# Second attention of a fused transformer layer, walked in pairs of steps on TensorE

## The edit

TensorE now walks the steps in pairs: both scores of the next pair, both value products of this pair, then the background labels of the pair. The planner of this stage counts in pairs too: its delays are halved, VectorE's work on a finished group is put into the list at once, the waits after a group (gap and the wait for the bank's own addition) are replaced by one ahead of a group, for the bank that it takes, and the rates of PACE_B are per pair. The other engines' programs follow: VectorE and SyncE normalize and turn the finished head pair ahead of the masks of the next pair, and take a pair's background one place later. The scores, exponentials, masks and value products themselves are the same. Left out of the diff below is only GpSimd's loop over the labels, which is changed in the same way.

```diff
@@ -180,6 +180,7 @@
         self.o_at = {}
         self.turn_steps = 1
         self.dve, self.room, self.freed, self.gap = [], 0.0, set(), 1
+        self.pairs = False
 
     def put(self, *label):
         self.out.append(label)
@@ -189,6 +190,13 @@
 
     def vector(self, steps, cost, *label, then=None):
 
+        if self.pairs:
+            steps //= 2
+            if not steps:
+                self.put(*label)
+                if then:
+                    self.later(1, then)
+                return
         self.later(steps, lambda: self.dve.append((cost, label, then)))
 
     def step(self, rate, cap, room):
@@ -269,6 +277,43 @@
                     self.put("xload", b + 4)
             else:
                 self.turn_ln(b, i)
+
+    def bank_free(self):
+
+        j = self.take_bank()
+        before = self.group_bank[j][1]
+        while isinstance(before, int) and before not in self.freed:
+            yield 0
+        return j
+
+    def out_proj_b(self, b):
+        for hf in range(2):
+            j = yield from self.bank_free()
+            for c in range(NCH):
+                self.put("o_mm", b, hf, c, j)
+                yield 1
+            self.vector(0, 1, "o_add", b, hf, j, then=lambda j=j: self.freed.add(j))
+            self.vector(0, 1, "o_stat", b, hf, j, then=partial(self.stats_put, b, "b2", hf))
+
+    def ffn_b(self, b):
+        while (b, self.ln_at.get((b, "b2"))) not in self.turned:
+            yield 0
+        j = yield from self.bank_free()
+        self.l_at["b", b] = (self.n_lora, j)
+        self.n_lora += 1
+        for c in range(NCH):
+            self.put("l_mm", b, c, j)
+            yield 0.3
+        self.vector(0, 0.4, "l_cp", b, j, then=lambda j=j: self.freed.add(j))
+        for hf in range(2):
+            j = yield from self.bank_free()
+            self.f_at["b", b, hf] = j
+            for c in range(NCH):
+                self.put("f_mm", b, hf, c, j)
+                yield 1
+            self.put("f_end", b, hf, j)
+            self.vector(0, 1.1, "f_add", b, hf, j, then=lambda j=j, hf=hf: self.added(b, hf, j, False))
+            yield 1
 
     def turn_ln(self, b, i):
         self.put("ln_turn", b, i)
@@ -362,9 +407,9 @@
     def after_b(self, t):
         four = range(4 * t, 4 * t + 4)
         for b in four:
-            yield from self.out_proj(b, False)
+            yield from self.out_proj_b(b)
         for b in four:
-            yield from self.ffn(b, "b2", False)
+            yield from self.ffn_b(b)
 
 
 PREP_STEPS = range(-2, 62, 4)
@@ -388,7 +433,7 @@
 ROOM_LEAST = 0.2
 ANY = 1e9
 LAST_PAIR = 8
-PACE_B = (4.2, 3, 3, 3.4)
+PACE_B = (8, 6.4, 6.4, 6.6)
 
 
 def plan_background(blocks):
@@ -420,23 +465,25 @@
         step(("end_k", n), 1e9, 1e9)
         n += 1
     p.n_groups_a = len(p.group_bank)
-    p.gap = 1
+    p.gap = 0
     p.credit = 0.0
+    p.pairs = True
+    p.turn_steps = 4
     p.banks = [("pBb", "proj"), ("pBc", "proj")]
     p.gens = [p.project(behind, len(ahead))]
     p.made.update(ahead)
     nb = len(blocks)
-    for s in range(nb + 5):
-        if s >= 2 and s - 2 < nb:
-            t, c, j = blocks[s - 2]
+    for d in range(-1, nb // 2 + 2):
+        if d >= 2 and 2 * d - 3 < nb:
+            t, c, j = blocks[2 * d - 3]
             if j == 4 * t + 3 and c == HB // 2 - 1:
                 p.gens.append(p.after_b(t))
-        rate = PACE_B[blocks[min(s, nb - 1) if s >= 0 else 0][0]]
-        step(("b", s), rate, rate)
-        if s + 2 < nb:
-            t, c, j = blocks[s + 2]
+        rate = PACE_B[blocks[min(max(2 * d, 0), nb - 1)][0]]
+        step(("b", d), rate, rate)
+        if 2 * d + 4 < nb:
+            t, c, j = blocks[2 * d + 4]
             while t and not p.made.issuperset([("q", t, c)] + [("v", t, c // 4, tb) for tb in range(4)]):
-                step(("b", s), 8, 8)
+                step(("b", d), 8, 8)
     for k in range(4):
         p.banks.insert(0, (f"pS{k}", "exp"))
     n = 0
@@ -995,16 +1042,15 @@
         in_b[0] = 1
         pe.wait_ge(ro_w, qk_no["q", 0, HA - 1] + 1)
         pe.wait_ge(vone, 1)
-        for s in range(-2, NB + 5):
-            first = s >= 2 and s - 2 < NB and blocks[s - 2][2] == 0
-            if 0 <= s - 2 < NB and not first:
-                step_by(s - 2)
-            for label in work.get(("b", s), ()):
+        for d in range(-1, NB // 2 + 2):
+            for s in (2 * d + 2, 2 * d + 3):
+                if s < NB:
+                    step_bs(s)
+            for s in (2 * d, 2 * d + 1):
+                if 0 <= s < NB:
+                    step_by(s)
+            for label in work.get(("b", d), ()):
                 background(label)
-            if 0 <= s + 2 < NB:
-                step_bs(s + 2)
-            if first:
-                step_by(s - 2)
         for i in range(n_late["end_b"]):
             for label in work["end_b", i]:
                 background(label)
@@ -1323,14 +1369,15 @@
                                  bass.AP(y.tensor, y.offset, [list(y.ap[0]), [VB, 4], [1, 64]]),
                                  cols_bc(rb[i % 2][:, 4 * k:4 * k + 4], 64), OP.mult).then_inc(b_n, 1)
 
-        for s in range(-2, NB + 5):
-            if 0 <= s < NB and 128 * blocks[s][2] >= QT * blocks[s][0]:
-                mask(s)
-            if 0 <= s - 2 < NB:
-                t, c, j = blocks[s - 2]
+        for d in range(-1, NB // 2 + 3):
+            if 0 < 2 * d - 1 < NB:
+                t, c, j = blocks[2 * d - 1]
                 if j == 4 * t + 3:
-                    norm_b(t * (HB // 2) + c, s - 2)
-            for label in work.get(("b", s), ()):
+                    norm_b(t * (HB // 2) + c, 2 * d - 1)
+            for s in (2 * d, 2 * d + 1):
+                if 0 <= s < NB and 128 * blocks[s][2] >= QT * blocks[s][0]:
+                    mask(s)
+            for label in work.get(("b", d - 1), ()):
                 background(label)
         for i in range(n_late["end_b"]):
             for label in work["end_b", i]:
@@ -1418,9 +1465,6 @@
         for g in range(len(ahead)):
             project(g)
 
-        for label in work.get(("b", -2), ()) + work.get(("b", -1), ()):
-            if label[0] == "p_ev":
-                project(label[1])
         for s in range(NB):
             t, c, j = blocks[s]
             q0 = q_lo(t, j)
@@ -1431,9 +1475,10 @@
                 ac.wait_ge((d_xt, d_x3)[s // 2][2 + s % 2], 64)
             ac.activation(EB[s % EB_RING][:, :, q0:QT], pS[s % 2][:, :, q0:QT], AF.Exp, scale=0.125,
                           bias=EXPB_SHIFT).then_inc(b_e, 1)
-            for label in work.get(("b", s), ()):
-                if label[0] == "p_ev":
-                    project(label[1])
+            if s % 2:
+                for label in work.get(("b", s // 2 - 1), ()):
+                    if label[0] == "p_ev":
+                        project(label[1])
 
 
     def gpsimd_program(po):
...
```

## What the kernel has to compute

```python
x = x + attn_a(layernorm(x))       # 8 heads, two softmax maps, a tanh gate
x = x + ffn(layernorm(x))
x = x + attn_b(layernorm(x))       # the attention of this change
x = x + ffn(layernorm(x))

def attn_b(x):                     # T = 2048, D = 1024, 16 heads of 64
    q, k, v = split(x @ W_qkv)     # heads
    q, k = rope(q, k)
    att = einsum('bhtd,bhsd->bhts', q, k) / 8 + causal_mask
    y = einsum('bhts,bhsd->bhtd', softmax(att), v)
    return merge_heads(y) @ W_o

def ffn(x):                        # w: kernel rounded to 4 bits
    return x @ w + bias + (x @ a) @ b
```

## Where the time went without the edit

| | before |
|---|---|
| time, median of 3 | 1551.56 us (1551.47 to 1551.61) |
| time of the profiled execution | 1552.02 us |
| its span on the slowest core | 1550.5 us (all cores: 1542.0 to 1550.5) |
| TensorE busy | 1457.6 us, 94% of the span |
| ScalarE busy | 1199.7 us, 77% |
| VectorE busy | 1112.5 us, 72% |
| GpSimd busy | 656.6 us, 42% |
| granted TensorE clock | 0.993 of full speed |

### Its profile

How to read it: one execution, slowest core, us unless ns; L and a number is a source line. 1 busy time by engine, 2 the same in 40 slices (tenths; PEclk the granted TensorE clock), 3 DMA queues, 4 the chain that set the end, 5 groups by cost and what they waited for, 6 DMA issues and landing times.

```text
span 1550.5 us, 43675 instructions; the slowest of 8 cores (1542.0 to 1550.5 us)
## 1 busy us (share of the span) xinstructions
PE 1457.6 (94%) x13187; PEld 743.4 (48%) x13187; DVE 1112.5 (72%) x2060; ACT 1199.7 (77%) x1743; POOL 656.6 (42%) x1035
## 2 busy tenths in 40 slices
PE   4899998899999999999999999999999999999998
PEld 1344444455555555555555555544344344444443
DVE  5465668889999999998999999764665635433355
ACT  3765759999999999999999999711367777887830
POOL 2210237646566666656666676662411312000000
PEclk9999999999999999999999999999999999999999
DMA  8736033111111211112011310356211243322234
GB/s 168 136 84 157 7 105 91 36 47 21 41 42 36 50 25 48 41 36 55 20 48 41 63 61 14 60 93 97 71 40 37 48 77 86 60 95 56 90 80 145
DMA packets 133981, 101.20 MB, mean 65 GB/s; under 512 B 100736, under 2 KB 119296, under 8 KB 133760
## 3 DMA queue, kind: packets, MB, share of 16 engines
q1 hardware_dynamic: 117440, 83.54, 20.6%
q0 software_dynamic: 16320, 14.88, 6.8%
HBM read 68.17 MB, written 17.83 MB: 55 GB/s over the span
## 4 chain that ended last, share of the span: by engine, by line
PE 65%; DVE 8%; issue 8%; ACT 7%; DMA 5%; POOL 4%; DVEq 0%; SPq 0%; ACTq 0%; POOLq 0%
PE pY L858 10%; PE pqk L722 9%; PE pL L824 6%; PE pYb L989 6%; PE pS L965 5%; PE pD L845 5%; ACT E L1402 4%; PE pB L778 3%; PE pBc L925 3%; PE pBb L925 3%; PE pB L806 3%; PE pS L925 3%; DVE Sx L1223 3%; DVE Sx L1225 2%; ACT xn L1432 2%
## 5 line engine op out<-in xcount | busy, mean ns | idle before, releaser
L1402 ACT ACTIVATE E<-Sx 128x1024 bf16<-128x1024 f32 x384 | 405.9, 1057 | 9.8 <-DVE Sx L1225 6.4
L1223 DVE TENSOR_TENSOR Sx<-pL,Gt 128x512 f32<-128x512 f32 x512 | 351.6, 687 | 69.3 <-PE pL L826 45.1
L1432 ACT ACTIVATE xn<-pS 128x1024 bf16<-128x1024 f32 (+1 forms) x320 | 276.8, 897 | 76.7 <-PE pS L967 66.6
L858 PE MATMUL pY<-V,E 128*128 128x129 bf16 x4096 | 306.9, 221 | 25.3 <-ACT E L1402 21.7
L1389 ACT ACTIVATE Gt<-pD 128x512 bf16<-128x512 f32 x512 | 305.1, 596 | 16.6 <-DVE V L1155 11.9
L858 PEld LDWEIGHTS pY<-V,E 128*128 128x128 bf16 x4096 | 251.5, 98 | 115.3 <-issue 79.1
L1225 DVE TENSOR_TENSOR Sx<-pL,Gt 128x512 f32<-128x512 f32 x384 | 261.6, 681 | 0.0
L824 PE MATMUL pL<-Q,K 64*128 64x256 bf16 x1024 | 197.6, 273 | 5.7 <-DVE Sx L1225 1.1
L845 PE MATMUL pD<-Qn,K 128*128 128x256 bf16 x1024 | 194.7, 271 | 6.4 <-ACT Gt L1389 6.3
L826 PE MATMUL pL<-Q,K 64*128 64x256 bf16 x1024 | 198.9, 274 | 0.0
L965 PE MATMUL pS<-Q,K 64*128 64x512 bf16 (+1 forms) x320 | 113.6, 356 | 9.0 <-ACT xn L1432 6.7
(11 more groups left out here) (227 smaller groups left out, 2525.7 us busy)
## 6 DMA issues: line engine op xcount, KB each, us to landing
x<-xN SPq DMA_DIRECT2D x32, 512.0 KB, 4.4
x<-x SPq DMA_DIRECT2D x32, 512.0 KB, 3.5
out<-x SPq DMA_DIRECT2D x16, 512.0 KB, 2.9
x<-fker SPq DMA_DIRECT2D x3, 2048.0 KB, 9.1
x<-WoT SPq DMA_DIRECT2D x2, 2048.0 KB, 9.9
qp<-qb SPq DMA_DIRECT2D x128, 32.0 KB, 1.9
w_q<-WqT POOLq DMA_DIRECT2D x2, 1024.0 KB, 14.6
w_k<-WkT POOLq DMA_DIRECT2D x2, 1024.0 KB, 14.3
```

The lines of the kernel that those rows point to most:

```text
L858: m = pe.matmul(pY[sg][:, VA * b:VA * (b + 1)], E[s % E_RING][:, sg, jj, 128 * b:128 * (b + 1)], V[:, 2 * k + jj, VA * h:VA * (h + 1)], st ...
L1223: m = ve.tensor_tensor(sx[:, 0, :], pL[2 * (s % 2)][:, :], gt[:, :], OP.add)
L1402: ac.activation(e[:, :, :, :], Sx[s % S_RING][:, :, :], AF.Exp).then_inc(s_e, 1)
L1432: ac.activation(EB[s % EB_RING][:, :, q0:QT], pS[s % 2][:, :, q0:QT], AF.Exp, scale=0.125, bias=EXPB_SHIFT).then_inc(b_e, 1)
```

## Expected

TensorE was taken to bound the kernel where the change acts, busy 58.45 of 60 us in the second attention. Terms summed -30 + 18 = -12 us, giving 1540 us, range 1524 to 1554.

## Timing with the edit

The edit cost 0.90% of the run time.

| | before | after |
|---|---|---|
| time, median | 1551.59 us | 1565.81 us |
| ratio of after to before | | 1.0090 (1.0067 to 1.0113) |
| span of the profiled execution | 1550.5 us (core 3) | 1563.2 us (core 6) |
| TensorE busy | 1457.6 us | 1441.5 us |
| ScalarE waiting ahead of an exponential | 76.7 us | 122.8 us |

A forecast was written before the change was run, and what follows sets the result against it.

The forecast's parts named there:

- waits for transposes: Inside the second attention's new background list, waits for transposes were to add 3 us.
- The gain of the pairs: Second attention: two scores side by side save one turn each way per pair, 160 x 0.19 = 30 us off TensorE.
- the strongest way to the other side: Second scores wait 0.2 us for exponentials, list dry 10 pairs earlier still: about 1558 us; chance of slower 0.17.
- The list that runs dry: Background list empty about 14 pairs before the second attention's end, 14 x 0.75 giving 10 us of TensorE idleness.
- The end: Four last blocks' normalizations stand behind all output projections on VectorE, adding 5 us.

## Review

### Why the prediction was wrong

The forecast was 1540 us, 12 below the kernel before: 30 us off TensorE by fewer turns, 18 given back by an early dry list, waits for transposes and a late normalization at the end. Measured were 1565.81 us, 14.2 above. The main cause is that the new background list, not the order of the products, brought waits that cost more than the pairs gain. With the new list, but TensorE walking single steps, the kernel took 1582.40 us, so the list costs some 31 us and the pairs give back 16.6. Two details of the list cost 10.4 and 9.3 us, and with both undone the kernel takes 1546.16 us, 0.4% below the kernel before.

**The step that failed: every pair was taken to gain, and nothing was put against the first quarter.** The sum multiplied 0.19 us by all 160 pairs and put nothing down as lost in the first 16 (steps 0 to 32, the first quarter). There the kernel became 12.1 us longer (59.8 for 47.7 us). At a rate of exactly eight products per pair, a projection group of eight fills a pair, and the label that starts its evacuation falls into the next pair's list. Evacuation and the swap (four transfers that exchange the halves of a projected key) then start a pair late, while the rotation on VectorE that needs the swapped key keeps its place, and they close a ring with the normalization of the finished head pair: VectorE normalizes (1.4 us), SyncE issues a transpose (1.2) and four transfers (2.5), the last of these has landed 1.8 us after its issue began, and VectorE rotates before it normalizes again. The chain of waits runs through four such rounds (core 6); over the quarter a round takes 7.2 to 8.4 us, against 5.5 to 6.1 in the kernel before. A rate of 8.01, which puts that label (and one product with it) back into its own pair, cut VectorE's waits for the swaps from 21.6 to 3.9 us in that quarter (core 6), brought the rounds to 5.7 or 5.8 us, the time from 1565.81 to 1555.43 us and the quarter to 50.6. With the label left where it was and only SyncE's transpose moved behind the swap, the gain was about half of that (1560.87 us). The clock is part of these 10.4 us: on core 6 its grant in the quarter rose from 0.90 to 0.97; its share was not separated. The rows that the forecast used were all from 1302 us on, the third and fourth quarter and the end, where this list of projections is over.

**The gain of the pairs: the mechanism was right, the term too large.** With TensorE alone put back to single steps the kernel took 1582.40 us, so the pairs are worth 16.6 us and not 30. The turns cost nearly what was read (0.16 us per pair, where 0.19 was forecast), but saving them shortens only 128 pairs: the first quarter is bound by the ring (59.8 us with either order), and the last 16 pairs, without background, by ScalarE (28.2 us, 27.8 in single steps). In the 128 pairs TensorE works 20.8 us less and idles 5.5 us more (15.9 against 10.4). Half of that idleness are longer waits of scores for ScalarE's exponentials (5.6 us against 2.9), since a second score needs the second exponential of the pair before. The forecast named this wait, at 0.2 us in most pairs, as the strongest way to the other side; it exists, at a fraction of that price.

**The list that runs dry: right.** Forecast were 14 empty pairs and 10 us; the trace has the last 16 pairs without background, TensorE busy for 18.35 of 27 us. (The 3 us that the forecast gave to waits for transposes inside the list stand in no run by themselves.) What failed is the remedy that seems to follow: with the last quarter's rate cut to 3.2, so that as much work is left for the end as before, the time rose to 1576.39 us.

**The end: the place was right, the price too small.** The forecast gave 5 us to normalizations that stand behind all output projections. TensorE waits 6.4 us there, and its granted clock, full before, is at half (0.50) for the products behind the wait: eight took 3.59 us, where eight ahead of it took 1.89. With the last four blocks planned as in the kernel before (step after step, a block's normalization ahead of the next blocks' additions), on top of the rate of 8.01, the stretch behind the last exponential fell from 52.5 to 44.1 us and the time by 9.3; of the 8.4 us in the stretch 6.4 were the wait and 2.0 the slower products behind it. The Trainium skill ("TensorE: Matmul & The Clock Gate", section "HAM oscillation — how this bites in real kernels") describes this: a wait for a transfer between bursts lets the clock fall, and the next burst starts cold. This trace agrees, 3.59 us against 1.89 for eight products of the same size.

**What stays open.** Pairs give 16.6 us, the two list faults cost 19.7, and the change as a whole 14.2; so about 11 us are lost elsewhere (14.2 + 16.6 - 19.7), if the effects add, and to within some 3 us, as each ratio's interval is about 0.2% wide to either side. With both faults undone TensorE still idles 31.7 us in the second attention, against 17.7 before (medians of the eight cores), and 7.5 of these 14 us lie in the last 16 pairs (8.1 against 0.6). They are the likely bulk of it; no run isolated them.

### What to carry to other kernels

When a stage is regrouped, its list of background work is regrouped with it: check in which group each label lands that starts a transfer or an evacuation, above all where a rate equals a group's size exactly. Follow one round of every in-order queue through all engines (here VectorE, SyncE, transfer, VectorE) and compare its length with the work per round; do this in each stage, not only in the one whose rows are at hand. In this planner, with unlimited credit behind the loop, what is emitted at once is also executed in that order: a block's normalization must stand ahead of the next blocks' additions.

### What the runs showed of the hardware

- A turn between 64-row and 128-row products costs TensorE about 0.1 us each way (0.31 us from a 512-column score to the values, 0.22 to another score of the same kind; eight values take 0.35 us ahead of a score, 0.26 ahead of a background product). With one turn each way less per pair TensorE worked 0.16 us less per pair. The Trainium skill ("TensorEngine Tiling (Array Packing)", Key Properties) says that a change of tiling mode drains the engine; the 0.1 us lost at each change agree with that, though no run here shows the draining itself.
- Waits cost twice. After TensorE stood still for 4.34 and 6.43 us, the next eight products ran at half the clock, 1.2 of 2.4 GHz (a grant of 0.50; 3.57 and 3.59 us, where 1.89 is full speed). The changed kernel's mean granted clock is 0.987 in the median of the cores, against 0.997 before; on core 6 it was 0.90 in the first quarter, and 0.97 once the label was back in its pair and the waits shorter, so there the low clock followed the waits.
- SyncE's four issues of one swap (four transfers of 32 KB) took 2.5 us, while the last transfer had landed 1.82 us after its issue began: in a round of 7.2 us the issues were the largest piece.
